# Scores of sixteen small heads as two half-array products, and a causal mask added in PSUM

## The chip, the cores and the metric

The kernel runs on one core of a Trainium2 chip. The metric is the device time of one execution in microseconds, as the median of the runs. The engines are called PE (TensorE, the matrix products), DVE (VectorE), ACT (ScalarE), POOL (GpSimd) and SP (SyncE, which issues DMAs). SBUF is the working memory with 128 partitions, and PSUM is the memory that PE writes its products to, here eight banks of 128 partitions by 512 float32 elements.

## The reference

The program is a decoder of four layers. Each layer has three blocks (self-attention, attention over a context, feed-forward), and each block is followed by `x = layernorm(x + block(x))`. x has 16 samples of 128 rows and 256 features. Five of the blocks are softmax attention with 16 heads of 16 features, and these are what the change touches. In short, for one sample:

```python
q, k, v = project(x or ctx)                      # 128 x 256 each, 16 heads of 16
scores = einsum("htd,hsd->hts", q, k) / 4        # 16 heads, 128 x 128
scores = where(causal, scores, -inf or -1e9)     # L1 self-attention and L3's first attention
scores = scores + attention_mask                 # L1 attention over the context
out = einsum("hts,hsd->htd", softmax(scores), v) # then an output projection, except in L3
```

The attention of layer 2 over the context has one key and value head that all sixteen query heads share, and no mask. The second attention of L3 has no mask either.

## The kernel before

One function, `attention_stage` (lines 213 to 578), is used five times. The table names the stages.

| stage | mask | keys | output projection |
|---|---|---|---|
| L1_attn | causal | own, with rotary tables | yes |
| L1_xattn | from a tensor, loaded by DMA | of the context | yes |
| L2_xattn | none | one shared head | yes |
| L3_self | causal | own | no |
| L3_cross | none | of the context | no |

A stage works in four turns of four samples. A turn projects q, k and v of its samples, and then goes through eight units. A unit j is one sample u = j // 2 and one half c = j % 2 of the features, which is eight heads. For each unit the following happens.

- POOL spreads the keys (`spread_unit`, line 300, or `recalled_keys`, line 305, in L2_xattn): it multiplies the 128 partitions of the unit's transposed keys, which are eight heads of 16 features, by a 0/1 table of head against partition. The result `km` has eight blocks of 128 partitions by 128 keys, and in each block only the 16 partitions of one head are not zero. There are two such buffers.
- PE multiplies the unit's transposed queries, as weights, by these blocks (`scores`, line 402): two float32 products of 128 rows by 512 columns into two PSUM banks. A float32 product is two passes in the trace, so a unit has four matmul records and four weight loads. There are two pairs of score banks, used in turn.
- DVE reads the scores. With a mask, it first writes scores * 1/4 + mask from PSUM to SBUF (line 545). Then it takes the maximum of each row and head (line 548) and subtracts it (line 549) into the buffer `pr`. Without a mask, the two last instructions read PSUM, and Exp applies the 1/4 as its scale.
- ACT takes Exp in place (line 493).
- PE turns the eight blocks of probabilities by products with the identity (`turn_probs`, line 422), ACT copies them to SBUF (line 490), and PE multiplies them by the values and a column of ones (`values`, line 414).
- After each second unit DVE divides by the sums (lines 553 and 556). In stages with an output projection PE turns the result (line 430), ACT moves it (line 501), PE projects (line 436), and DVE adds the residual and takes its statistics (lines 128 and 133). In L3's stages DVE adds a bias (line 560), the residual and the statistics itself.

The order is written out by hand. Each engine goes through steps j = 0 to 10 of a turn, and waits on semaphores that count upwards. PE at step j does the scores of unit j+1, the values of unit j-1, the turning of unit j, and, at some steps, the turning or projection of an output. ACT at step j copies the turned unit j-1 and takes Exp of unit j; the move of a turned output comes behind these. DVE at step j handles the scores of unit j, then, at even steps, the normalisation of a sample, for which it waits until PE has done the values of unit j-1, and the residual of the sample before. The scores of unit j+1 wait for the spread of unit j+1 and until DVE has subtracted in unit j-1. A spread waits until PE has used its buffer for the unit two before. At the end of a turn DVE normalises four samples (line 154), while POOL spreads the first keys of the next turn.

The first stage, `delta_stage`, uses only parts of PE's array in some products. Line 907 multiplies 64 partitions by 32 columns; its loop goes through four groups of 32 columns and, within each, through the lower and the upper 64 partitions. Line 938 has products of 32 partitions by 32 columns, and line 831 a product of one column on all 128 partitions, ahead of a change.

Of the kernel before, what the change touches and what calls it, by code (L numbers as in the profile page):

```python
# [18 lines left out]
BF16 = mybir.dt.bfloat16  # L19
U8 = mybir.dt.uint8  # L20
I32 = mybir.dt.int32
ALU = mybir.AluOpType
# [3 lines left out]
P = 128  # L26
# [70 lines left out]
def bc(ap, axis, n):  # L97

    ap = ap.unsqueeze(axis)
    shape = list(ap.shape)  # L100
    shape[axis] = n
    return ap.to_broadcast(shape)
# [110 lines left out]
def attention_stage(k, stage, src, dst, rope=False, cross=False, mask=None, affine=False, out_proj=True,  # L213
# [22 lines left out]
    half = [A(N) for _ in range(2)] if rope else None  # L236
    km = A(2, HH, P)
    va = A(TILES, H, DH + 1)
# [11 lines left out]
    UNITS = TILES * C  # L250
    STEPS = range(UNITS + 3)
    S_BANK, T_BANK, O_BANK, Y_BANK = 0, 4, 6, 7

# [8 lines left out]
    with nc.Block() as block:  # L262
# [17 lines left out]
        def _(pool):  # L280
            k.wait_weights(pool, stage)
            pool.memset(va[:, :, :, DH:DH + 1], 1.0).then_inc(ones_set, 1)

# [11 lines left out]
            def spread_unit(g, j):  # L295
                u, c = divmod(j, C)
                if j >= 2:
                    pool.wait_ge(scores_ready, g * UNITS + j - 1)
                keys = kT[:, c, u * P:(u + 1) * P]
                pool.tensor_tensor(km[:, j % 2, :, :], bc(keys, 1, HH), bc(w.heads, 2, P), ALU.mult  # L300
                                   ).then_inc(keys_spread, 1)

            def recalled_keys(g, u):
                keys = k.Y[:, bass.ds(g * TILES + u, 1), 0:P].rearrange("p a t -> p (a t)")
                pool.tensor_tensor(km[:, u % 2, :, :], bc(keys, 1, HH), bc(w.heads, 2, P), ALU.mult
                                   ).then_inc(keys_spread, 1)
# [46 lines left out]
        def _(pe):  # L353
# [33 lines left out]
            def units(g, more):  # L387
                def scores(j):
# [9 lines left out]
                    if j >= 2:  # L398
                        pe.wait_ge(shifted, g * UNITS + j - 1)
                    out = s_psum(j)  # L400
                    for b in range(2):
                        mm = nc.tensor.matmul(out[:, b * 4:b * 4 + 4, :], qT[:, c, u * P:(u + 1) * P],  # L402
                                              km[:, at % 2, b * 4:b * 4 + 4, :], start=True, stop=True)
                    mm.then_inc(scores_ready, 1)
# [59 lines left out]
        def _(act):  # L464
# [21 lines left out]
            def units(g, more):  # L486
                for j in STEPS:
# [3 lines left out]
                    if j < UNITS:  # L491
                        act.wait_ge(shifted, g * UNITS + j + 1)
                        nc.scalar.activation(pr[:, j % 2, :, :], pr[:, j % 2, :, :], ACT.Exp,  # L493
                                             scale=1.0 if mask else DH ** -0.5).then_inc(probs_ready, 1)
                    if more and j == UNITS + 1:
# [18 lines left out]
        def _(dve):  # L514
# [15 lines left out]
            def turn(g, chain, more):  # L530
                for j in STEPS:
                    if j < UNITS:
# [4 lines left out]
                        s = s_psum(j)  # L537
                        if mask:
                            if mask == "batch":
                                if j == 0:  # L540
                                    dve.wait_ge(mask_loaded, (g + 1) * 16)
                                m = mk[:, j // C, :]
                            else:
                                m = w.causal
                            chain(dve.scalar_tensor_tensor(out=pr[:, j % 2, :, :], in0=s, scalar=DH ** -0.5,
                                                           in1=bc(m, 1, HH), op0=ALU.mult, op1=ALU.add))
                            s = pr[:, j % 2, :, :]
# [23 lines left out]

            per = UNITS * (2 if mask else 1) + TILES * (1 if out_proj else 2) + norm.chained()
            norm.open(dve)
# [2623 lines left out]
def heads_mask():  # L3197
    return (np.arange(P)[:, None] // DH == np.arange(HH)[None, :]).astype(np.float32)

# [325 lines left out]
```

## Time and profile before

| | |
|---|---|
| median of 3 runs (5760.74 to 5765.56) | 5760.74 us |
| the profiled execution | 5752.95 us |
| its span in the trace | 5751.2 us |
| PE busy | 4003.0 us, 70% |
| DVE busy | 3546.3 us, 62% |
| ACT busy | 1289.1 us, 22% |
| POOL busy | 1073.6 us, 19% |

The busy times are of the whole program of fifteen stages. The rows further down are of one execution. A matmul's start is recorded and its end is modelled, so the distance between starts says more than the duration. The trace also gives the clock granted to TensorE as a share of 2.4 GHz, which at any one time is 0.5 or 1.

### The profile page before, as it was taken

The page shows a single profiled execution, that of the slowest core. Times are in us where ns is not written, and L with a number is a line of the kernel's source. Part 1 is how long each engine was busy: PE and PEld are TensorE (multiplying, and loading weights), DVE is VectorE, ACT ScalarE, POOL GpSimd, SP SyncE. Part 2 cuts the span into 40 slices and gives each one's busy share as a digit, 9 for nine tenths or more (in the row PEclk, how much of TensorE's full clock was granted, in tenths as well). Part 3 has the DMA queues.
Part 4 walks back from the last instruction along what each step waited for, and adds up shares of the span by engine and source line. Part 5 has one row for each costly group of instructions (what it writes and reads, how often), then busy time and mean ns, then how long its engine had stood idle before and what let it go on. Part 6 is the DMA issues. An engine that isn't in the chain of part 4 may idle for free. (4 is left out here: it accounts for less than half of the span.)

```text
span 5751.2 us, 124731 instructions
## 1 busy us (share of the span) xinstructions
PE 4003.0 (70%) x49763; PEld 2790.3 (49%) x49763; DVE 3546.3 (62%) x9363; ACT 1289.1 (22%) x2427; POOL 1073.6 (19%) x1120
## 2 busy tenths in 40 slices
PE   2676667666776754958777547757855777886897
PEld 1455555555555534745555324435532555554554
DVE  6989898889889641035544548872444454434445
ACT  1222222222222211312222311102333222321111
POOL 1322232223222132032222000000100122211000
PEclk7888888888888886978877755557866887887999
DMA  1011111110011002720000000000000000000000
GB/s 55 21 32 27 27 23 32 23 31 23 22 32 27 24 9 110 284 79 0 0 35 7 13 3 0 0 11 30 0 6 5 5 0 25 8 1 6 15 18 26
DMA packets 65147, 157.37 MB, mean 27 GB/s; under 512 B 7024, under 2 KB 54128, under 8 KB 60656
## 3 DMA queue, kind: packets, MB, share of 16 engines
q1 hardware_dynamic: 63088, 145.74, 8.3%
q8 instruction: 384, 6.29, 0.5%
q0 software_dynamic: 1536, 4.20, 0.2%
q14 instruction: 139, 1.14, 0.1%
HBM read 138.37 MB, written 11.53 MB: 26 GB/s over the span
## 5 line engine op out<-in xcount | busy, mean ns | idle before, releaser
L754 POOL TENSOR_TENSOR weights<-weights,arena 128x64 f32<-128x64 f32 x512 | 395.1, 793 | 1043.4 <-DVE arena L1272 1043.3
L144 POOL TENSOR_TENSOR arena<-arena,eps 128x4 f32<-128x4 f32 (+2 forms) x76 | 16.1, 212 | 2281.6 <-DVE arena L139 2281.6
L1322 DVE TENSOR_TENSOR arena<-arena 128x120 f32<-128x120 f32 (+27 forms) x1888 | 396.5, 250 | 4.3 <-DVE arena L1315 2.7
L1315 DVE TENSOR_TENSOR arena<-arena 128x120 f32<-128x120 f32 (+27 forms) x1888 | 388.4, 244 | 6.3 <-DVE arena L1322 2.8
L831 PE MATMUL psum<-arena 128*32 128x1 bf16 x639 | 114.2, 179 | 389.7 <-DVE arena L1284 307.8
L402 PE MATMUL psum<-arena 128*128 128x512 f32 x640 | 356.2, 690 | 16.8 <-ACT arena L482 11.2
L422 PE MATMUL psum<-ident,arena 128*128 128x128 f32 x1280 | 219.1, 327 | 210.6 <-ACT arena L493 210.6
L414 PEld LDWEIGHTS psum<-arena 128*128 128x128 f32 x2048 | 284.4, 217 | 101.0 <-issue 60.6
L300 POOL TENSOR_TENSOR arena<-arena,weights 128x1024 f32<-128x1024 f32 x128 | 242.3, 1900 | 405.3 <-PE psum L402 340.2
L831 PEld LDWEIGHTS psum<-arena 128*32 128x32 bf16 x639 | 60.3, 94 | 524.7 <-DVE arena L1284 270.9
L414 PE MATMUL psum<-arena 128*128 128x17 f32 x2048 | 276.5, 279 | 33.4 <-ACT arena L490 33.4
L1603 PE MATMUL psum<-arena 128*128 128x512 f32 x576 | 260.0, 597 | 50.5 <-DVE Y L1667 35.8
L422 PEld LDWEIGHTS psum<-ident,arena 128*128 128x128 f32 x1280 | 180.0, 172 | 232.8 <-ACT arena L493 232.6
L938 PE MATMUL psum<-arena 32*32 32x64 f32 x12288 | 265.1, 227 | 20.8 <-issue 20.1
L553 DVE RECIPROCAL arena<-psum 128x16 f32<-128x16 f32 x80 | 20.6, 257 | 388.2 <-PE psum L414 388.2
L907 PE MATMUL psum<-arena 64*32 64x64 f32 (+3 forms) x8192 | 236.4, 371 | 29.5 <-issue 29.5
L1284 DVE TENSOR_TENSOR arena<-psum,arena 128x640 f32<-128x640 f32 x256 | 196.3, 806 | 95.9 <-PE psum L907 78.4
L938 PEld LDWEIGHTS psum<-arena 32*32 32x32 f32 x12288 | 224.6, 112 | 48.9 <-issue 30.8
L493 ACT ACTIVATE arena<-arena 128x1024 f32<-128x1024 f32 x160 | 169.7, 1061 | 350.5 <-DVE arena L549 349.6
L490 ACT COPY arena<-psum 128x1024 f32<-128x1024 f32 x160 | 162.1, 1013 | 311.8 <-PE psum L422 311.8
L1272 DVE TENSOR_TENSOR_SCAN arena<-weights 128x320 f32<-128x320 f32 x256 | 214.6, 838 | 2.6 <-issue 2.6
L907 PEld LDWEIGHTS psum<-arena 64*32 64x32 f32 x8192 | 167.9, 128 | 75.6 <-issue 52.6
(451 smaller groups left out, 8530.3 us busy)
## 6 DMA issues: line engine op xcount, KB each, us to landing
arena<-in_experts_L_ffn SPq DMA_DIRECT2D x23, 2180.0 KB, 8.4
weights<-L_decay_rows SPq DMA_DIRECT2D x256, 160.0 KB, 3.5
arena<-in_ctxT SPq DMA_DIRECT2D x16, 512.0 KB, 3.3
arena<-in_experts_L_ffn SPq DMA_DIRECT2D x18, 384.0 KB, 3.0
weights<-in_w_L_ffn SPq DMA_DIRECT2D x1, 3072.0 KB, 10.0
L_ffn_x_sorted<-arena SPq DMA_DIRECT2D x1, 2944.0 KB, 10.1
arena<-L_ffn_x_sorted SPq DMA_DIRECT2D x23, 128.0 KB, 7.9
L_ffn_y_sorted<-arena SPq DMA_DIRECT2D x23, 128.0 KB, 8.2
```

The costliest lines, as they stand in the source:

```text
L300: pool.tensor_tensor(km[:, j % 2, :, :], bc(keys, 1, HH), bc(w.heads, 2, P), ALU.mult).then_inc(keys_spread, 1)
L402: mm = nc.tensor.matmul(out[:, b * 4:b * 4 + 4, :], qT[:, c, u * P:(u + 1) * P], km[:, at % 2, b * 4:b * 4 + 4, :], start=True, stop=True)
L414: mm = nc.tensor.matmul(o_psum[:, c * HH + h, :], pT[:, j % 2, h, :], v, start=True, stop=True)
L422: mm = nc.tensor.transpose(pt_psum[:, h, :], pr[:, j % 2, h, :], k.ident[:, :])
L754: a = pool.tensor_tensor(blocks, bc(w.minus_eye, 1, 2), bc(beta[:, at, 2 * b:2 * b + 2], 2, Q), ALU.mult)
L907: mm = nc.tensor.matmul(out[:, :, off:off + P - Q * q], kq[heads, p % 2, j, 0, Q * q:Q * (q + 1)], kq[heads, p % 2, j, :, Q * q:P], start= ...
L938: mm = nc.tensor.matmul(ps[group(j), 2 + cc, i * DK:(i + 1) * DK], LB[hf][group(j), n, b, 0, at:at + Q], ur[group(j), n, earlier, :], star ...
L1272: dve.tensor_tensor_scan(decay[:, p % 2 * 2 + hh, :], rows[:, quad(cc, hh, mp), :], init[:, hh * 2 * SEG:(hh + 1) * 2 * SEG], 0.0, ALU.mul ...
L1284: dve.tensor_tensor(LB[hf][:, quad(cc, hh, mp), :, :, :], ps[:, 2 * hh:2 * hh + 2, 0:2 * SEG].rearrange("p b (k t) -> p b k t", t=SEG), bc ...
L1315: dve.tensor_tensor(part, bc(lanes[:, j + 1:, j], 2, n), bc(inv[:, j, cols], 1, below), ALU.mult).then_inc(s["links"], 1)
L1322: dve.tensor_tensor(inv[:, j + 1:, cols], inv[:, j + 1:, cols], part, ALU.add).then_inc(s["links"], 1)
L1603: mm = nc.tensor.matmul(ps[:, bank, :], W[s][name][:, c, f * P:(f + 1) * P], xT[:, g, c, :], start=(c == 0), stop=(c == C - 1))
```

## The change

A unit's eight heads are now laid on four key blocks instead of eight. The 0/1 table has four columns, and column h holds the heads h and h+4, so that a block holds one head in partitions 0 to 63 and another in partitions 64 to 127. The spread on POOL writes 512 elements a partition instead of 1024. The first score product of a unit uses the lower 64 partitions of queries and keys and gives heads 0 to 3; the second uses the upper 64 and gives heads 4 to 7. They go to the same two banks as before.

In the two causal stages the mask instruction on DVE is gone. Instead PE first multiplies the identity by the mask, both in bf16, into the two banks, and the score products are added to it there (`start=not causal`). The mask is of large negative numbers and zeros, added to the scores before the division by 4, and the division is now in Exp's scale there. The bf16 copies of the identity (all five stages) and of the mask (two stages) are made by POOL at the start of a stage, ahead of the memset of the ones and of the staging of x. The stage with the loaded mask keeps DVE's mask instruction.

```diff
-    km = A(2, HH, P)
+    km = A(2, HH // 2, P)
+    ident_h, causal_h = A(P, dtype=BF16), A(P, dtype=BF16)
...
+    causal, added = mask == "causal", mask == "batch"
...
             k.wait_weights(pool, stage)
+            pool.tensor_copy(ident_h, k.ident)
+            if causal:
+                pool.tensor_copy(causal_h, w.causal)
             pool.memset(va[:, :, :, DH:DH + 1], 1.0).then_inc(ones_set, 1)
...
-                pool.tensor_tensor(km[:, j % 2, :, :], bc(keys, 1, HH), bc(w.heads, 2, P), ALU.mult
+                pool.tensor_tensor(km[:, j % 2, :, :], bc(keys, 1, HH // 2), bc(w.heads, 2, P), ALU.mult
                                    ).then_inc(keys_spread, 1)
...
+                    for b in range(2 if causal else 0):
+                        nc.tensor.matmul(out[:, b * 4:b * 4 + 4, :], ident_h, bc(causal_h, 1, HH // 2),
+                                         start=True, stop=False)
                     for b in range(2):
-                        mm = nc.tensor.matmul(out[:, b * 4:b * 4 + 4, :], qT[:, c, u * P:(u + 1) * P],
-                                              km[:, at % 2, b * 4:b * 4 + 4, :], start=True, stop=True)
+                        rows = slice(b * P // 2, (b + 1) * P // 2)
+                        mm = nc.tensor.matmul(out[:, b * 4:b * 4 + 4, :], qT[rows, c, u * P:(u + 1) * P],
+                                              km[rows, at % 2, :, :], start=not causal, stop=True)
...
-                                             scale=1.0 if mask else DH ** -0.5).then_inc(probs_ready, 1)
+                                             scale=1.0 if added else DH ** -0.5).then_inc(probs_ready, 1)
...
-                        if mask:
-                            if mask == "batch":
-                                if j == 0:
-                                    dve.wait_ge(mask_loaded, (g + 1) * 16)
-                                m = mk[:, j // C, :]
-                            else:
-                                m = w.causal
+                        if added:
+                            if j == 0:
+                                dve.wait_ge(mask_loaded, (g + 1) * 16)
                             chain(dve.scalar_tensor_tensor(out=pr[:, j % 2, :, :], in0=s, scalar=DH ** -0.5,
-                                                           in1=bc(m, 1, HH), op0=ALU.mult, op1=ALU.add))
+                                                           in1=bc(mk[:, j // C, :], 1, HH), op0=ALU.mult, op1=ALU.add))
...
 def heads_mask():
-    return (np.arange(P)[:, None] // DH == np.arange(HH)[None, :]).astype(np.float32)
+    return (np.arange(P)[:, None] // DH % (HH // 2) == np.arange(HH // 2)[None, :]).astype(np.float32)
```

## Rows read from the trace of the kernel before

**Rows 1.** Stretches by stage: length, busy us (instructions) by engine, granted clock, DMA.

```profile
2527.82:2889.76 361.94, 287.15 (x1216) 197.57 (x1216) 191.84 (x229) 86.60 (x115) 98.16 (x65) 0.81 0.01 4
2889.76:3220.94 331.18, 256.74 (x1152) 184.27 (x1152) 159.69 (x197) 93.49 (x128) 77.25 (x49) 0.80 0.05 18
3958.03:4219.37 261.34, 210.40 (x1056) 153.76 (x1056) 118.49 (x165) 79.56 (x112) 39.17 (x29) 0.84 0.03 12
4531.19:4845.22 314.03, 236.23 (x1056) 167.81 (x1056) 171.10 (x221) 85.45 (x96) 69.29 (x46) 0.79 0.01 2
4845.22:5126.10 280.88, 230.07 (x1056) 162.65 (x1056) 127.54 (x189) 84.95 (x96) 69.29 (x45) 0.81 0.04 17
```

**Rows 2.** Groups by line and shape: busy us, mean ns | idle before, releasers.

```profile
L402 PEld LDWEIGHTS psum<-arena 128*128 128x128 f32 x640 | 132.9, 227 | 137.3 <-issue 111.2 <-ACT arena L482 12.9 <-ACT arena L477 6.2
L549 DVE TENSOR_TENSOR arena<-arena 128x1024 f32<-128x1024 f32 x96 | 140.3, 1461 | 3.3
L549 DVE TENSOR_TENSOR arena<-psum,arena 128x1024 f32<-128x1024 f32 x64 | 78.3, 1224 | 2.2
```

**Rows 3.** Timeline of L3_self's last turn: start us, length us, engine, line [idle before].

```profile
4808.70 1.07 PE L422 MATMUL psum<-ident,arena 128*128 128x128 f32 x8
4809.61 1.88 PE L402 MATMUL psum<-arena 128*128 128x512 f32 x4
...
4811.02 1.22 DVE L545 SCALAR_TENSOR_TENSOR arena<-psum,weights 128x1024 f32<-128x1024 f32 x1
...
4814.79 1.06 ACT L493 ACTIVATE arena<-arena 128x1024 f32<-128x1024 f32 x1 [3.97 <-DVE arena L549]
...
4815.90 1.82 PE L422 MATMUL psum<-ident,arena 128*128 128x128 f32 x8 [2.72 <-ACT arena L493]
...
4817.52 2.88 PE L402 MATMUL psum<-arena 128*128 128x512 f32 x4
...
4820.23 1.85 PE L414 MATMUL psum<-arena 128*128 128x17 f32 x16
...
4823.79 0.43 DVE L133 BATCH_NORM_STATS2 arena<-arena 128x6 f32<-128x256 f32 x1
```

**Rows 4.** Timeline of PE: a turn's first scores and last projection, L1_attn, L2_xattn.

```profile
2726.90 1.98 PE L402 MATMUL psum<-arena 128*128 128x512 f32 x4 [0.68 <-ACT arena L482]
...
2794.50 2.07 PE L436 MATMUL psum<-weights,arena 128*128 128x256 f32 x4 [0.78 <-ACT arena L501]
...
4092.01 0.69 PE L402 MATMUL psum<-arena 128*128 128x512 f32 x1 [1.51 <-POOL arena L305]
...
4150.47 1.13 PE L436 MATMUL psum<-weights,arena 128*128 128x256 f32 x4 [0.60 <-ACT arena L501]
```

**Rows 5.** Timeline of POOL and DVE: L1_attn's addition, L1_xattn's subtraction, L2_xattn's normalisation.

```profile
2538.39 1.27 POOL L293 TENSOR_TENSOR arena<-arena 128x512 f32<-128x512 f32 x1 [7.48 <-DVE arena L525]
...
3090.61 1.90 POOL L300 TENSOR_TENSOR arena<-arena,weights 128x1024 f32<-128x1024 f32 x1 [2.43 <-PE psum L402]
3091.06 2.53 DVE L549 TENSOR_TENSOR arena<-arena 128x1024 f32<-128x1024 f32 x1
...
4154.51 3.80 POOL L305 TENSOR_TENSOR arena<-Y,weights 128x1024 f32<-128x1024 f32 x2
...
4154.58 5.00 DVE L154 TENSOR_SCALAR X<-arena 128x256 f32 x4 [1.40 <-POOL arena L146]
```

**Rows 6.** Stretch of 0.1 us, line 907 alone: PE, weight loads, granted clock.

```profile
1021.15:1021.25 0.10, 0.06 (x8) 0.06 (x14) 1.00 0.00 0
```

**Rows 7.** Timeline of PE in the first stage, from all rows to 32.

```profile
1007.52 0.18 PE L831 MATMUL psum<-arena 128*32 128x1 bf16 x1
1007.63 0.59 PE L938 MATMUL psum<-arena 32*32 32x64 f32 x27
```

**Rows 8.** Timeline of PE: values of L1_attn's last unit; bf16 products of L2_ffn.

```profile
2874.44 3.60 PE L414 MATMUL psum<-arena 128*128 128x17 f32 x16 [1.62 <-ACT arena L490]
...
4241.02 3.60 PE L2888 MATMUL psum<-arena 128*128 128x512 bf16 x8 [1.10 <-ACT arena L2912]
```

More of the change, by code:

```diff
@@ L304, in recalled_keys @@
                 keys = k.Y[:, bass.ds(g * TILES + u, 1), 0:P].rearrange("p a t -> p (a t)")
-                pool.tensor_tensor(km[:, u % 2, :, :], bc(keys, 1, HH), bc(w.heads, 2, P), ALU.mult
+                pool.tensor_tensor(km[:, u % 2, :, :], bc(keys, 1, HH // 2), bc(w.heads, 2, P), ALU.mult
                                    ).then_inc(keys_spread, 1)
@@ L570, in turn @@
                 chain.end()
-            per = UNITS * (2 if mask else 1) + TILES * (1 if out_proj else 2) + norm.chained()
+            per = UNITS * (2 if added else 1) + TILES * (1 if out_proj else 2) + norm.chained()
             norm.open(dve)
```

## The prediction

> **What bounds the kernel now.** First the table of stretches [rows 1]: the five stages that use the changed function take 362, 331, 261, 314 and 281 us, 1549 us of 5751; nothing else is touched. In none of them is an engine full: in L3_self PE is busy 236 of 314 us and DVE 171. So a chain across engines sets the pace, and the view to read is the order of time [rows 3]. It shows two units of L3_self's last turn. DVE works for 3.77 us on a unit's scores (mask from 4811.02, maximum, subtraction), ACT's Exp follows at 4814.79, PE turns the probabilities at 4815.90, then takes the score products of a later unit at 4817.52 because they stand next in its order, then the value products at 4820.23; DVE normalises and ends with the statistics at 4823.79 + 0.43, and only then starts the next unit's mask, 13.2 us after the first. The unit between runs beside this. So of every two units one DVE softmax and one set of score products lie on the chain. A turn has four such softmaxes (units 0, 3, 5, 7) and five such product sets (0, 2, 3, 5, 7). At a turn's start the set of unit 2 and that of unit 3 are both ahead of the normalisation, and units 1 and 2 are off the chain.
>
> Two more waits are seen. A subtraction on DVE that reads SBUF alone stretches to 2.53 us when a spread on POOL lies across its start, and ends 1.1 us after POOL does [rows 5]: the 96 of that form take 1461 ns in the mean against 1224 ns of the 64 that read PSUM, so 96 x 0.237 = 22.8 us of stalls [rows 2]. And L2_xattn's normalisation, four instructions, takes 5.00 us in front of the turn's first maximum because two spreads run at that time [rows 5].
>
> TensorE's clock moves between its two levels within a unit: eight turned blocks take 1.07 us at 2.4 GHz and 1.82 us right after PE had stood waiting, four score passes 1.88 and 2.88 us [rows 3], sixteen value products 1.85 us and, at 1.2 GHz throughout, 3.60 us [rows 3, 8].
>
> **DVE in the causal stages.** The mask instruction goes: 1.22 us and its wait, 1.26 us, on each of four softmaxes on the chain. The maximum and the subtraction then read PSUM; that form never stalls (1224 ns in the mean) [rows 2]. There is a stage that shows the outcome: L3_cross has the same projections, order and norm as L3_self and differs by having no mask and by one extra DMA. It takes 280.9 us against 314.0, so L3_self should gain **33 us** [rows 1], if its score products cost PE what they do now. For L1_attn the like stage is L2_xattn, which has the output projection and no mask: from the first score product of a turn to the last output projection 2794.50 - 2726.90 = 67.6 us against 4150.47 - 4092.01 = 58.5 us [rows 4]; 9.1 us by 4 turns is **37 us**. The stalls of L1_attn's subtractions are in this. That these differences exceed 4 x 1.26 = 5.0 us a turn is the clock: PE waits less for DVE and works more at the higher level.
>
> **The score products.** Now a unit has two products of 128 rows by 512 columns, each of two passes: four starts 0.43 us apart, 1.72 us and a tail of 0.16 [rows 3]. After, one product uses partitions 0 to 63 and the other 64 to 127, on two banks. Products on parts of the array do run beside each other: in the first 0.06 us of a burst of line 907, whose products take 64 rows by 32 columns, eight are under way; four groups of columns alone would allow only four, so both row halves work [rows 6]. So two passes of time, 0.86 us, remain. Added is the change between whole and half array, twice a unit. The nearest rows are two starts 0.11 us apart, a product of one column on all rows and then one on 32 rows [rows 7]; so twice 0.11 at the least. At most a tail and an exposed weight load each time, 2 x (0.16 + 0.23) = 0.78 [rows 2, 3]. I take 0.4, as the load here is four times as wide as in the row: 1.26 us instead of 1.72, 0.46 saved at the high clock (0.15 to 0.64).
>
> In the causal stages two bf16 products stand before them: eight such take 3.60 us at the low clock, 0.42 each, so 0.21 each at the high one [rows 8]. 0.43 + 0.86 + 0.4 = 1.69 us against 1.72: **nothing**, which is what the comparison above needs. (With 0.78 it would be 0.35 us worse, 5 sets x 8 turns = 14 us.)
>
> Against it, a page of the Trainium skill, "TensorEngine Tiling (Array Packing)", section "Tiling Modes", says that a change of tiling mode, not of the tile alone, drains TensorE. Rows 7 show a change that costs little, behind a product of one column; behind 512 columns no row here shows it. By that rule the upper price holds.
>
> What the 0.46 us is worth: the value products also wait for ACT's copy, which takes about 1 us after the turning, and in stages with an output projection ACT first moves a turned block; there only the sets at the turn's start pay fully. L1_xattn: three sets by 0.46 and two by 0.3, 2.0 us a turn, **8 us**. L2_xattn: three by 0.46 less what ACT covers, 1.0 us a turn, **4 us**. L3_cross: 5 x 0.46 x 4 = 9 us, of which I keep **4**, because PE will wait about as much longer for DVE, and the clock falls behind such waits.
>
> **The spreads on POOL.** 1024 elements take 1.90 us; 512, by an addition of that size on POOL, 1.27 us [rows 5]; bounds 0.95 (half) and 1.90. Products hardly wait for them, but stalls shrink: L1_xattn has a third of the 22.8 us, 7.6, and loses about **6**; L2_xattn's normalisation ends some 1.3 us earlier in three turns, **4 us**.
>
> **Added copies.** POOL makes a bf16 identity in five stages and a bf16 mask in two, ahead of the staging of x for which PE waits; 128 columns each. Bounds 0 and 1.27 us [rows 5]; by the size I take 0.3, 7 x 0.3 = **2 us lost**, nothing hides it. Exp's scale costs nothing, it is an operand of the same instruction.
>
> Sum: 33 + 37 + 8 + 4 + 4 + 6 + 4 - 2 = 94 us. The profiled execution took 5752.95 us (span 5751.2), after it 5659; the median of the three runs is 5760.74, 7.8 higher, so I forecast **5667 us**.
>
> **Rivals.**
> (a) The halves don't run beside each other. Nothing in the trace shows two products with all 128 columns do. Then a set costs 1.72 + 0.4, with the mask 2.55. Causal: 0.83 x 5 x 8 = 33 us off the 70; other stages: 0.4 x 5 x 12 = 24 us lost in place of 16 gained; copies and POOL as above. 70 - 33 - 24 + 10 - 2 = 21 us gained: 5740.
> (b) Drains at the upper price: 14 us lost in the causal stages and two thirds of the 16 in the others: 94 - 14 - 11 = 69, 5692.
> (c) The clock takes back the gain of the three stages without a causal mask: PE's shorter work leaves longer waits, and turning goes from 1.07 to 1.82 us [rows 3]. If one more turning and part of one score set per turn fall to the low level, some 2 us by 12 turns, 24 us: 94 - 24 = 70, 5691. For it: PE waited 2.7 us just before the slow turning of rows 3. Against it: the five stages differ much in their waits and yet have granted clocks of 0.79 to 0.84 [rows 1].
> (d) The clock rises further in the causal stages than in the like ones, as PE's wait before the units' turning shrinks: another 4 us a turn over 8 turns, 32 us: 5635.
> (e) Slower than before: halves of the array keep the clock at 1.2 GHz through the units of all five stages. Values would cost 1.75 us more and turning 0.75 more [rows 3, 8], on five value sets and five turnings of each turn, 12.5 us by 20 turns: 250 us against the 94, 5917. It decides from 38% of that. Against it: the first stage runs on 32- and 64-row products, and the stretch of rows 6 has a granted clock of 1.00.
>
> **How the numbers follow.** Forecast 0.55, (a) 0.12, (b) 0.12, (c) 0.10, (d) 0.07, (e) 0.04. The range takes in (b), (c) and (d), and the bounds of the copies and spreads, and stops short of (a) and (e), which hold 0.16: 5615 to 5720. A difference under 0.2%, 11.5 us, can't be told from no change. Only (e) is slower, with 0.01 for it in part; between it and (a) a mixture could end near the old time: faster 0.91, same 0.04, slower 0.05.
>
> **What would show it.** Right: L3_self near 281 us and L1_attn near 325; the line of the scores with four matmuls in two pairs, each pair started within some 10 ns; the four plus the two bf16 ones in about 1.7 us at the high clock; no DVE subtraction over 1.3 us in the causal stages; spreads at about 1.2 us. Wrong in the products: four starts 0.43 us apart, (a). Wrong in the drains: a gap over 0.3 us between a set and the weight loads beside it, (b). Wrong in the clock: a granted clock under 0.75 in L1_xattn, L2_xattn or L3_cross, where it is 0.80, 0.84 and 0.81, (c), or in all five, (e). The prediction is wrong as a whole if L3_self stays above 300 us.

## The result and the profile after

The kernel after takes 5742.27 us (median of 20 runs, 5724.27 to 5782.17), the one before 5763.23 us beside it (20 runs, 5757.81 to 5769.54). The ratio is 0.9969, with a 95% interval of 0.9956 to 0.9982. It is faster by 21 us (0.3%), less than a quarter of the 94 us that were forecast, and lies outside the forecast's range of 5615 to 5720.

The table of stretches of the kernel after, for the five stages in the order of [rows 1]: length, busy us (instructions) of PE, weight loads, DVE, ACT and POOL, granted clock, DMA share, GB/s.

```profile
2538.35:2844.51 306.16, 258.61 (x1280) 172.05 (x1280) 141.55 (x197) 86.24 (x115) 71.23 (x68) 0.88 0.01 4
2844.51:3185.43 340.92, 275.96 (x1152) 199.88 (x1152) 150.46 (x197) 93.67 (x129) 51.11 (x52) 0.68 0.05 18
3921.97:4207.63 285.66, 236.13 (x1056) 174.01 (x1056) 113.63 (x166) 79.66 (x113) 25.52 (x30) 0.69 0.03 11
4517.85:4808.16 290.31, 240.48 (x1120) 163.15 (x1120) 126.87 (x189) 84.98 (x96) 42.53 (x48) 0.76 0.01 3
4808.16:5104.53 296.37, 248.41 (x1056) 175.79 (x1056) 126.86 (x189) 84.99 (x96) 42.17 (x47) 0.68 0.04 16
```

The two causal stages (first and fourth line) became 55.8 and 23.7 us shorter than in [rows 1], 79.5 together. The other three became 9.7, 24.3 and 15.5 us longer, 49.5 together, and their granted clock fell from 0.80, 0.84 and 0.81 to 0.68, 0.69 and 0.68. PE has less to do in them and is busy longer: 236.13 us in place of 210.40 in L2_xattn, with as many instructions.

The edits themselves did what they say. From the groups by line and shape (busy us, mean ns, idle before, releasers):

```profile
L554 DVE TENSOR_TENSOR arena<-arena 128x1024 f32<-128x1024 f32 x32 | 39.2, 1225 | 1.1
L305 POOL TENSOR_TENSOR arena<-arena,weights 128x512 f32<-128x512 f32 x128 | 133.7, 1050 | 446.3 <-PE psum L411 380.2 <-ACT arena L486 65.6 <-POOL arena L298 0.5
```

Of the 96 subtractions that read SBUF alone [rows 2] the 32 of L1_xattn are left, and none stalls (1225 ns in the mean, from 1461). A spread takes 1.05 us in place of 1.90 [rows 5]. The timeline of PE in L1_attn shows two sets of score products with their mask products, at the high clock:

```profile
2782.80 0.59 PE L407 MATMUL psum<-arena 128*128 128x512 bf16 x2 [0.77 <-ACT arena L491]
2783.32 1.13 PE L411 MATMUL psum<-arena 64*128 64x512 f32 x4
2784.39 0.60 PE L407 MATMUL psum<-arena 128*128 128x512 bf16 x2
```

A set with its mask is 2784.39 - 2782.80 = 1.59 us, of which the four half-array passes take 1.07. That the halves run beside each other is seen in a stretch of 0.1 us that begins just ahead of a set in L3_cross: two matmuls have started in it.

```profile
4911.95:4912.05 0.10, 0.06 (x2) 1.00 0.00 0
```

What became of the time in L3_cross is told by its groups by line, of PE alone. Before:

```profile
L414 PE MATMUL psum<-arena 128*128 128x17 f32 x512 | 72.6, 286 | 9.0 <-ACT arena L490 9.0
L402 PE MATMUL psum<-arena 128*128 128x512 f32 x128 | 69.6, 678 | 2.8 <-ACT arena L482 2.8
L422 PE MATMUL psum<-ident,arena 128*128 128x128 f32 x256 | 40.2, 307 | 25.4 <-ACT arena L493 25.4
```

And after:

```profile
L423 PE MATMUL psum<-arena 128*128 128x17 f32 x512 | 91.0, 325 | 9.6 <-ACT arena L499 9.0
L431 PE MATMUL psum<-ident,arena 128*128 128x128 f32 x256 | 52.9, 375 | 21.7 <-ACT arena L502 21.7
L411 PE MATMUL psum<-arena 64*128 64x512 f32 x128 | 51.0, 896 | 2.8 <-ACT arena L491 2.8
```

The score products give 18.6 us back. The values and the turning, which nobody touched, cost 18.4 and 12.7 us more. PE doesn't wait longer before the turning, it waits 3.7 us less. (In L1_xattn that wait went from 52.5 to 42.9 us, in L2_xattn from 27.8 to 29.4.) So the loss isn't a new wait; it is the same work at the lower clock. Where that happens is plain in the timeline of PE in this stage:

```profile
4917.21 1.97 PE L431 MATMUL psum<-ident,arena 128*128 128x128 f32 x8 [2.02 <-ACT arena L502]
4919.11 2.08 PE L411 MATMUL psum<-arena 64*128 64x512 f32 x4
4921.12 3.60 PE L423 MATMUL psum<-arena 128*128 128x17 f32 x16
4924.55 1.95 PE L431 MATMUL psum<-ident,arena 128*128 128x128 f32 x8
4926.43 2.08 PE L411 MATMUL psum<-arena 64*128 64x512 f32 x4
4928.44 3.60 PE L423 MATMUL psum<-arena 128*128 128x17 f32 x16
```

and in its table of stretches of 4 us (length, PE busy, granted clock, DMA):

```profile
4918.00:4922.00 4.00, 4.00 (x15) 0.50 0.00 0
4922.00:4926.00 4.00, 4.00 (x20) 0.50 0.00 0
...
4934.00:4938.00 4.00, 4.00 (x15) 0.50 0.00 0
```

Behind a wait of 2.02 us PE works for over 20 us without a pause, and the clock stays at 1.2 GHz all the time. The turning at 4917.21 is that of unit 3 of a turn. Before, the turning of unit 3 stands behind waits of 1.47 to 1.74 us. In one of the four turns the same order of work ran at 2.4 GHz there:

```profile
5019.05 1.09 PE L422 MATMUL psum<-ident,arena 128*128 128x128 f32 x8 [1.74 <-ACT arena L493]
5019.98 1.88 PE L402 MATMUL psum<-arena 128*128 128x512 f32 x4
5021.70 1.85 PE L414 MATMUL psum<-arena 128*128 128x17 f32 x16
5023.40 1.07 PE L422 MATMUL psum<-ident,arena 128*128 128x128 f32 x8
```

In the other three the clock fell there too, but for about one score set only, as it did behind unit 5 of this turn:

```profile
5030.06 1.09 PE L422 MATMUL psum<-ident,arena 128*128 128x128 f32 x8 [2.17 <-ACT arena L493]
5030.98 3.46 PE L402 MATMUL psum<-arena 128*128 128x512 f32 x4
5034.24 2.01 PE L414 MATMUL psum<-arena 128*128 128x17 f32 x16
5036.10 1.07 PE L422 MATMUL psum<-ident,arena 128*128 128x128 f32 x8
```

So the clock fell before the change as well, and came back sooner. The next turning, that of unit 4, took 1.07 us in all four turns before and 1.95 in all four after.

### The profile page after: what moved, and what is told of

Read it like the earlier page. It is cut to its first block and busy times, and to the rows that moved or that the text cites. A ratio compares the mean times of both kernels' runs of the same rounds, so it can differ in the third digit from the quotient of the medians.

```text
span 5731.1 us, 124882 instructions
## 1 busy us (share of the span) xinstructions
PE 4043.4 (71%) x49891; PEld 2806.6 (49%) x49891; DVE 3438.7 (60%) x9299; ACT 1289.1 (22%) x2427; POOL 954.7 (17%) x1127
## 5 line engine op out<-in xcount | busy, mean ns | idle before, releaser
L423 PEld LDWEIGHTS psum<-arena 128*128 128x128 f32 x2048 | 319.2, 245 | 152.4 <-ACT arena L499 100.0
L423 PE MATMUL psum<-arena 128*128 128x17 f32 x2048 | 331.6, 308 | 34.3 <-ACT arena L499 32.8
L431 PE MATMUL psum<-ident,arena 128*128 128x128 f32 x1280 | 244.1, 353 | 141.9 <-ACT arena L502 141.9
L1608 PE MATMUL psum<-arena 128*128 128x512 f32 x576 | 260.5, 598 | 50.5 <-DVE Y L1672 35.8
L431 PEld LDWEIGHTS psum<-ident,arena 128*128 128x128 f32 x1280 | 205.9, 191 | 163.2 <-ACT arena L502 162.8
L553 DVE TENSOR_REDUCE arena<-psum 128x8 f32<-128x1024 f32 x128 | 156.2, 1221 | 152.8 <-PE psum L411 148.4
L411 PE MATMUL psum<-arena 64*128 64x512 f32 x640 | 230.7, 811 | 8.4 <-ACT arena L491 5.6
```

Of the source, the lines that this page charges most:

```text
L411: mm = nc.tensor.matmul(out[:, b * 4:b * 4 + 4, :], qT[rows, c, u * P:(u + 1) * P], km[rows, at % 2, :, :], start=not causal, stop=True)
L423: mm = nc.tensor.matmul(o_psum[:, c * HH + h, :], pT[:, j % 2, h, :], v, start=True, stop=True)
L431: mm = nc.tensor.transpose(pt_psum[:, h, :], pr[:, j % 2, h, :], k.ident[:, :])
L1608: mm = nc.tensor.matmul(ps[:, bank, :], W[s][name][:, c, f * P:(f + 1) * P], xT[:, g, c, :], start=(c == 0), stop=(c == C - 1))
```

## The experiments

Two theories stood at the start. A: the clock falls because PE has less to do in each set of scores, whatever shape the products have. B: it falls because of the half-array products themselves. (In the expectation of e1, A still has PE waiting longer; the waits above did not grow by more than 1.6 us in a stage.) The table has every run: us of the five stages in the profiled execution, median, and ratio to the kernel before, run beside it. A stage's time is that of one execution.

| | L1_attn | L1_xattn | L2_xattn | L3_self | L3_cross | median | ratio, 95% |
|---|---|---|---|---|---|---|---|
| before | 361.9 | 331.3 | 261.3 | 314.0 | 280.9 | 5763 | |
| after | 306.2 | 340.9 | 285.7 | 290.3 | 296.4 | 5742 | 0.9956 to 0.9982 |
| e1_full_elsewhere | 329.0 | 333.3 | 261.1 | 293.0 | 278.1 | 5712 | 0.9903 to 0.9936 |
| e2_mask_only | 318.3 | 333.0 | 261.1 | 286.2 | 278.5 | 5688 | 0.9859 to 0.9892 |
| e3_twice | 329.0 | 332.6 | 264.7 | 290.4 | 282.6 | 5710 | 0.9880 to 0.9923 |
| e4_zero_mask | 311.8 | 319.3 | 254.1 | 293.1 | 289.9 | 5691 | 0.9863 to 0.9905 |
| e5_mixed | 321.5 | 319.3 | 254.1 | 285.1 | 275.7 | 5667 | 0.9821 to 0.9855 |
| e6_fill | 310.8 | 346.9 | 261.1 | 295.3 | 271.0 | 5697 | 0.9848 to 0.9907 |
| e7_mixed_fill | 319.7 | 317.0 | 249.4 | 275.1 | 270.3 | 5639 | 0.9774 to 0.9807 |
| e8_half_columns | 360.8 | 336.0 | 279.2 | 314.0 | 287.9 | 5790 | 1.0035 to 1.0070 |
| e9_zero_fill | 306.8 | 313.1 | 249.4 | 261.3 | 262.4 | 5607 | 0.9726 to 0.9758 |
| e10_fill_48 | 318.4 | 292.1 | 261.1 | 298.5 | 271.0 | 5657 | 0.9809 to 0.9842 |
| e11_mixed_fill_32 | 313.3 | 295.2 | 246.8 | 276.2 | 262.4 | 5592 | 0.9694 to 0.9727 |
| e12_after_fill_48 | 305.1 | 294.1 | 252.4 | 270.1 | 258.4 | 5592 | 0.9693 to 0.9725 |
| e13_zero_fill_32_48 | 299.3 | 291.2 | 246.7 | 264.3 | 262.0 | 5580 | 0.9673 to 0.9705 |
| e14_before_fill_48 | 327.9 | 305.7 | 256.9 | 282.1 | 273.3 | 5651 | 0.9799 to 0.9831 |
| e15_mask_fill_48 | 326.6 | 301.1 | 256.9 | 286.2 | 273.3 | 5644 | 0.9783 to 0.9815 |

**Parts of the change.** e1 goes back to whole-array products and wide spreads in the stages without a causal mask, e2 in all five (`HB = HH`). The edit of e1, in part:

```diff
+    HB = HH // 2 if causal else HH
-    km = A(2, HH // 2, P)
+    km = A(2, HB, P)
...
-                        rows = slice(b * P // 2, (b + 1) * P // 2)
+                        rows = slice(b * P // 2, (b + 1) * P // 2) if HB < HH else slice(0, P)
+                        blocks = slice(0, 4) if HB < HH else slice(b * 4, b * 4 + 4)
```

> The half-array products only in the two causal stages; the other three stages go back to eight key blocks and products of all 128 rows. Theory A (the clock falls because PE's shorter sets leave it waiting longer) and theory B (the clock falls because of the half-array products themselves) both expect the three stages back at about 331, 261 and 281 us with a granted clock of 0.80 or more, the causal ones as in the changed kernel (306 and 290), and 5690 us in all (5670 to 5705). If the loss of the three stages lies in something else of the change (the copies, the code), they stay near 341, 286 and 296 and the whole near 5740.

> Only the mask's part of the change: the mask is added in PSUM by the bf16 product, and all stages keep eight key blocks and products of all rows. Theory A: a causal set costs 0.46 us more than with halves, on five sets of eight turns, 18 us more than the run with halves in the causal stages alone: about 5708. Theory B: without half-array products the clock of L3_self rises from 0.76 and the stage gets shorter than 290 us in spite of the longer sets: 5690 or less.

Without half-array products the three stages are back at their old times, so these products and their spreads are what cost them the 49.5 us. e1 lies 7 us above its range, because L1_attn, whose code it doesn't touch, took 329 us in place of 306. The mask product alone is worth 43.7 and 27.9 us in the causal stages, 71.5 in all, against 70 forecast, and that is more than the whole gain: e2 is faster than the kernel after by 54 us.

In the causal stages e2 came out as B expected, with L3_self at 286 us and a clock of 0.84, and not at A's 5708 us. Six runs have the causal code of the kernel after (after, e1, e3, e4, e6, e10): L1_attn took 306 to 329 us in them, 318 in the mean, and L3_self 290 to 299, 293 in the mean. With whole-array products (e2, e5) the means are 320 and 286. So without filling the halves give no clear gain in L1_attn and cost L3_self some 8 us.

**A against B.** e3 issues each half-array set twice in the three stages, so that the shape stays and PE's work grows.

```diff
-                    for b in range(2):
+                    for b in (0, 1) if causal else (0, 1, 0, 1):
```

> In the three stages without a causal mask each pair of half-array products is issued twice, so a set again takes about 1.9 us of PE, with nothing but half-array work in it. Theory A: PE waits as little as before the change, so the granted clock of the three stages is back at 0.78 or more and their times within 8 us of 331, 261 and 281; the whole near 5700. Theory B: the clock stays at 0.70 or less and the stages get longer than in the changed kernel, by 5 us or more each; the whole 5755 to 5775.

e8 turns it round: the kernel before, with whole-array products, but in the three stages each covers 256 columns.

```diff
+                        n = 4 if mask == "causal" else 2
...
-                        mm = nc.tensor.matmul(out[:, b * 4:b * 4 + 4, :], qT[:, c, u * P:(u + 1) * P],
-                                              km[:, at % 2, b * 4:b * 4 + 4, :], start=True, stop=True)
+                        mm = nc.tensor.matmul(out[:, b * 4:b * 4 + n, :], qT[:, c, u * P:(u + 1) * P],
+                                              km[:, at % 2, b * 4:b * 4 + n, :], start=True, stop=True)
```

> The kernel before, but in the three stages without a causal mask each score product has 256 columns instead of 512; the scores of the other four heads of eight are left as they stand in PSUM. So a set takes 0.86 us of PE, on the whole array, with no half and no change of mode. Theory A: the clock falls below 0.75 there and the stages are not shorter than before, 331, 261 and 281 us or more, although half of the score products are gone; the whole at 5755 or more. Theory B: nothing is on half the array, so the clock stays at 0.80 or more and each stage gains 5 to 10 us: 5730 to 5748.

L3_cross in the table of stretches, of e3:

```profile
4801.41:5083.96 282.55, 231.46 (x1184) 154.39 (x1184) 126.85 (x189) 84.93 (x96) 42.34 (x47) 0.84 0.05 17
```

and of e8:

```profile
4869.20:5157.07 287.87, 241.22 (x1056) 201.40 (x1056) 126.84 (x189) 84.97 (x96) 69.34 (x46) 0.67 0.04 16
```

Twice the half-array products bring the clock to 0.84 and the stage to 283 us; half the columns of whole-array products take it to 0.67. B falls in the three stages: the shape isn't the cause there. e8 does half of the score work of three stages, and leaves the scores of the other four heads of a unit as they stand in PSUM; it is slower than the kernel before, 5790 against 5763 us.

**Longer sets.** e4 adds a product with a zero mask to the half-array sets of the three stages, as the causal stages have one with theirs. e5 takes it in L1_xattn and L2_xattn only, and whole-array products in the three others.

```diff
-                    for b in range(2 if causal else 0):
+                    for b in range(2):
...
-                                              km[rows, at % 2, :, :], start=not causal, stop=True)
+                                              km[rows, at % 2, :, :], start=False, stop=True)
```

> In the three stages without a causal mask the two bf16 products on the whole array stand before the halves too, with a mask of zeros, as in the causal stages. A set then takes 1.6 us of PE instead of 1.2, about what it took before the change. Theory A: the granted clock is back at 0.78 or more in the three stages, and the whole comes to 5690 to 5705. Theory B: the halves are still there, so the clock lies between, 0.70 to 0.77, and the whole at 5710 to 5740.

> Each stage with the form that was shortest in the profiles so far: causal stages with the mask product and products of all rows (318 and 286 us), L1_xattn and L2_xattn with a zero mask product and halves (319 and 254), L3_cross as before the change (278). Theory A (what PE has to do per unit keeps the clock up; too little lets it fall): the stages repeat these times, so 5688 - 14 - 7 = 5667 us (5655 to 5680). Rival: the single profiles differ by chance and the two changed stages return to 333 and 261: 5685 to 5695.

The added product computes nothing, and L1_xattn falls from 341 to 319 us, L2_xattn from 286 to 254. L3_cross only comes to 290 at a clock of 0.75, where B had expected it, and L3_self takes as long with the same sets; e5 leaves L3_cross whole-array and gets 5667. Added work on PE pays, as A says, but sets of one length don't act alike in all stages.

**Filled waits.** Does the wait of PE ahead of a turning matter as well? e6 is the kernel after with 16 bf16 products of 128 columns, whose result nobody reads, ahead of the turning of units 0, 3, 5 and 7 in the three stages, the places of the softmaxes on the chain. e7 is e5 with them in all five. e9 is e4 with them in all five. e10 is e6 with 48 in L1_xattn, e11 is e7 with 32.

```diff
+                def fill(n):
+                    for _ in range(n):
+                        nc.tensor.matmul(ps[:, O_BANK, 3 * P:4 * P], ident_h, ident_h, start=True, stop=True)
...
                 def turn_probs(j):
+                    if not causal and j in (0, 3, 5, 7):
+                        fill(16)
```

> The changed kernel, and in the three stages without a causal mask PE does 16 bf16 products of 128 columns, whose result nobody reads, before it turns the probabilities of units 0, 3, 5 and 7, where it waits for Exp. Theory A: the waits are where PE does too little, so the granted clock of the three stages is at 0.80 or more and they take no longer than 331, 261 and 281 us, rather 5 to 10 us less; the whole 5665 to 5700. Rival C: the clock falls because of the small gaps that shorter sets leave in the run of units, and not in these waits: 0.72 or less, and the whole at 5740 or more.

> The kernel with a form chosen for each stage, with the same 16 unread products before units 0, 3, 5 and 7 in all five stages. Theory A: the granted clock rises to 0.88 or more in all five, turning and values after a wait run at the high level, and the whole is 15 to 40 us shorter than without: 5630 to 5655. Rival C: no gain, and the products delay PE where its wait is short, by 0.5 to 1 us, 10 to 20 us in all: 5675 to 5690.

> Zero-mask products and half-array products in the three stages without a causal mask, and the 16 unread products of e6 ahead of the turning of units 0, 3, 5 and 7 in all five stages. Theory A (what decides is how long PE works in a set and how long it waits before the turning): with sets of 1.6 us and filled waits the stages come out as the better of e4 and e7: L1_attn 306 to 320, L1_xattn 315 to 320, L2_xattn 248 to 255, L3_self 280 to 290, L3_cross 270 to 285, median 5620 to 5660. Rival C (sets of 1.6 us are too short in the two L3 stages whatever fills the waits): L3_self and L3_cross stay at 290 or more and below a granted clock of 0.78, median 5670 to 5700.

> As e6, with 48 instead of 16 unread products in L1_xattn alone, where e6 left waits of 1 to 2 us behind the 16. Theory A (PE's wait before the turning): L1_xattn falls from 347 to 333 us or less and its granted clock rises from 0.69 to 0.78 or more, median 5680 to 5690. Rival (the clock stays low because the score sets themselves are short, or PE is held up by the added products): L1_xattn 340 us or more, clock 0.72 or less, median 5692 or more.

> As e7, with 32 instead of 16 unread products at each of its places. Theory A (waits before the turning): what e7 left of low clock (0.81 in L1_xattn, 0.86 in L3_cross) rises, up to 10 us less than e7, 5628 to 5639. Rival (past the wait the added products only hold PE up): 16 x 0.053 us more at 80 places is 68 us of PE of which those not covered by a wait are lost, 5645 to 5690.

In e6 the filling gave L3_cross 25 us and L2_xattn 25, and nothing to L1_xattn (347 us). Its timeline of PE, here at unit 7 of a turn, suggests why:

```profile
3008.60 1.05 PE L430 MATMUL psum<-arena 128*128 128x128 bf16 x16
3012.49 1.97 PE L437 MATMUL psum<-ident,arena 128*128 128x128 f32 x8 [2.83 <-ACT arena L508]
```

The same place of that turn in e10:

```profile
3056.36 2.84 PE L430 MATMUL psum<-arena 128*128 128x128 bf16 x48
3060.25 1.09 PE L437 MATMUL psum<-ident,arena 128*128 128x128 f32 x8 [1.04 <-ACT arena L508]
```

Behind 16 products PE still waits 2.83 us, and the turning that follows takes 1.97 us; behind 48 it waits 1.04 us and the turning takes 1.09. Of the sixteen turnings of L1_xattn that stand behind a filling, eleven took over 1.9 us in e6, and none over 1.10 in e10. The wait just ahead doesn't decide alone: in e6 one took 1.10 us behind a wait of 3.17, and one 1.97 behind 0.59. L1_xattn falls to 292 us with the short sets as they are, and its granted clock rises from 0.69 to 0.91. The rival of e10, that short sets hold it down, falls. So does the rival of e9: with filled waits L3_self and L3_cross take 261 and 262 us with the same sets that took 293 and 290. In e11 the double filling didn't hold PE up on the whole; it gave 47 us more than e7, though not in L3_self (275 to 276 us). All three were better than the expectations of A.

A page of the Trainium skill, "TensorE: Matmul & The Clock Gate", section "HAM oscillation — how this bites in real kernels", describes a kernel whose bursts of matmuls are shorter than the waits between them, so that each burst begins at the low clock. The rows of e6 and e10 agree in part: 1.97 us behind the wait of 2.83, 1.09 behind that of 1.04. The rows of L3_cross after, at the low clock from 4918 to 4938 with no wait in between, show a loss that isn't in the waits alone.

**The worth of the change at a held clock.** e12 is the kernel after with 48 unread products in all five stages, e13 is e9 with 32, and 48 in L1_xattn. e14 is the kernel before with e12's filling, and the bf16 identity that it needs; e15 is e2 with it. The edit of e12 against e6:

```diff
-                    if not causal and j in (0, 3, 5, 7):
-                        fill(16)
+                    if j in (0, 3, 5, 7):
+                        fill(48)
```

> The change exactly as made, with 48 unread products of 128 bf16 columns ahead of the turning of units 0, 3, 5 and 7 in all five stages, and no zero-mask product. Theory A (the change is worth what was forecast as long as PE stays at its high level; the waits before the turning are what let it fall): L1_attn 305 to 313, L1_xattn 290 to 296, L2_xattn 245 to 255, L3_self 265 to 280, L3_cross 260 to 270, all clocks at 0.85 or more, median 5590 to 5625. Rival C (sets of 1.2 us need more work beside them than waits can take): L2_xattn and L3_cross stay at 0.82 or less and above 260 and 270, median 5640 or more.

> e9 with 32 unread products in place of 16, and 48 in L1_xattn. Theory A: L1_attn 300 to 306, L1_xattn 288 to 293, L2_xattn 246 to 249, the two L3 stages 255 to 262, median 5565 to 5590. Rival (past the wait the added products only hold PE up): the L3 stages come out above 265 and the median at 5600 or more.

> The kernel before, with the 48 unread products of e12 in all five stages. It tells how much of e12's 171 us is the change and how much the filled waits alone. If the forecast's terms hold at a held clock, the change is worth 70 us in the two causal stages and 26 in the others, 94 with the copies, so this kernel should take 5592 + 94 = 5686 us, with L1_attn near 340, L1_xattn 300 to 310, L2_xattn 254 to 260, L3_self near 305 and L3_cross 265 to 272. Rival 1 (the change is worth only its measured 18 us, the rest of e12 is the fill): 5610 to 5620. Rival 2 (the old kernel had little low clock to lose, so the fill is worth little to it): 5740 or more.

> The mask product with whole-array score products in all stages (e2), and the 48 unread products in all five. Against e14 it gives the mask product's worth at a held clock, against e12 that of the half-array products with their smaller spreads. By the forecast's terms: causal stages 70 us better than in e14; the other three equal to e14; e12 better than this by 8, 4 and 4 us of products and 10 of the spreads, about 26 us, so 5618. If half-array products are worth nothing even at a held clock: 5592 to 5600, with L3_cross at 258 to 262.

The five stages of e12 in the table of stretches:

```profile
2528.92:2834.04 305.12, 281.27 (x2048) 200.05 (x2048) 141.50 (x198) 86.05 (x115) 71.30 (x68) 0.96 0.01 4
2834.04:3128.10 294.06, 255.61 (x1920) 194.73 (x1920) 149.54 (x197) 94.28 (x129) 50.79 (x52) 0.91 0.06 21
3863.66:4116.07 252.41, 223.58 (x1824) 175.40 (x1824) 113.43 (x165) 79.58 (x113) 25.57 (x30) 0.91 0.03 13
4428.81:4698.87 270.06, 243.86 (x1888) 180.94 (x1888) 127.45 (x190) 84.70 (x96) 45.33 (x48) 0.92 0.01 3
4698.87:4957.28 258.41, 230.95 (x1824) 175.78 (x1824) 126.83 (x190) 84.70 (x96) 43.24 (x47) 0.92 0.05 18
```

Those of e14:

```profile
2528.58:2856.52 327.94, 294.88 (x1984) 214.52 (x1984) 191.94 (x229) 86.96 (x115) 98.41 (x67) 0.94 0.01 4
2856.52:3162.21 305.69, 272.72 (x1920) 207.77 (x1920) 159.78 (x198) 94.21 (x129) 77.59 (x52) 0.91 0.06 20
3899.23:4156.17 256.94, 231.90 (x1824) 181.05 (x1824) 118.61 (x165) 79.45 (x113) 39.30 (x30) 0.94 0.03 13
4468.97:4751.04 282.07, 246.91 (x1824) 189.08 (x1824) 173.03 (x221) 86.41 (x96) 71.66 (x46) 0.93 0.01 3
4751.04:5024.32 273.28, 247.11 (x1824) 191.07 (x1824) 129.44 (x190) 84.66 (x96) 71.98 (x47) 0.91 0.05 17
```

and L1_attn of e15:

```profile
2527.32:2853.90 326.58, 304.26 (x2048) 223.84 (x2048) 144.33 (x197) 86.26 (x115) 98.65 (x68) 0.93 0.01 4
```

The clock is now 0.91 to 0.96 in all stages of both kernels. The change as made takes 5592 us with the filling, the kernel before 5651: 59 us at the same filling, where it was worth 21 without. In the three stages it gains 11.6, 4.5 and 14.9 us, 31 together; the forecast had 8 + 4 + 4 of products and 10 of spreads, 26. In the causal ones it gains 22.8 and 12.0 us, 35 in place of 70. That half was not expected: e14 was to take 5686 us, and took 35 less, because the filling gives the causal stages of the old kernel 34 and 32 us.

The mask product alone, e15, gains nothing in the causal stages: against e14, L1_attn is 1.4 us shorter and L3_self 4.1 longer. It frees DVE, 192 to 144 us busy in L1_attn, but PE is busy 304 of 327 us there. Part of that is the filling, 45.5 us. The turning in L1_attn, of e14, e15 and e11:

```profile
L430 PE MATMUL psum<-ident,arena 128*128 128x128 f32 x256 | 34.5, 278 | 10.3 <-ACT arena L501 10.3
L439 PE MATMUL psum<-ident,arena 128*128 128x128 f32 x256 | 33.8, 275 | 0.0
L441 PE MATMUL psum<-ident,arena 128*128 128x128 f32 x256 | 34.1, 276 | 2.9 <-ACT arena L512 2.6
```

In e14 PE still waits 10.3 us there, in e15 not at all, so 48 products are more than the wait holds and keep PE from its turning. e11 has the causal stages of e15 with 32, and takes 313.3 and 276.2 us, 13 and 10 less. e12 is held up in the same way: with 16, 32 and 48 products the same L3_self takes 261, 264 and 270 us (e9, e13, e12). So half-array products, which relieve PE, are worth 21 and 16 us between e15 and e12, but 14 and 12 with 32 products (e11, e13) and 13 and 14 with 16 (e7, e9). The old kernel was run with 48 only. What it takes at its best filling, and so what the mask product is worth at a held clock, stays open. As 48 products use up PE's wait in e12 and e15 and not in e14, the 35 us of the causal stages may be too small for the change.

Without the filling it was the mask product that gave the 71.5 us, and the halves cost L3_self 8. So neither part of the change has a worth of its own: it depends on what PE's waits and clock leave for it. That in e2 the mask product raised the clock of L1_attn from 0.81 to 0.88 fits the forecast's reason, shorter waits of PE; no run separates it further.

e13 is the fastest, 5579.63 us (5568.06 to 5589.83), ratio 0.9689; e11 and e12 lie 12 us behind it, and the intervals still overlap.

## Why the prediction was wrong

- **The causal mask: right in sum.** 33 + 37 = 70 us were forecast from the like stages, 71.5 came with the mask product alone (e2), 79.5 in the profiled execution of the kernel after, and 65 in the mean of the six runs with its causal code. The two stages missed in opposite directions, so the close sum is partly luck: L1_attn gave 43.7 us (e2) and 44 (mean of six) for 37, L3_self 27.9 and 21 for 33. L3_self came to 290 us, not to 281. Of the 70 the forecast put 4 x 1.26 us in 8 turns, 40 us, down to DVE and the rest to the clock. e14 shows that filling PE's waits gives the same stages 34 + 32 = 66 us with the mask still on DVE; how the 71.5 us divide isn't shown.
- **The half-array set: right.** 1.17 to 1.25 us in L3_cross (the longest from 4911.99 to 4913.24) against 1.26, so it takes 0.31 to 0.39 us beyond its two passes of time of 0.86, where 0.4 was taken for the changes between whole and half array. Not all of that need be the change: the double set of e3 (4893.86 to 4895.78) takes 1.92 us, 0.20 beyond its 1.72. The rule that a change of tiling mode drains TensorE (the Trainium skill, "TensorEngine Tiling (Array Packing)", section "Tiling Modes") fits with a price, but not with the upper one of 0.78 us. The mask products come to 0.52 us against 0.43, the set with them to 1.59 against 1.69. Rivals (a) and (b) fall.
- **The spreads: 1.05 us against 1.27; the copies: 0.29 us each against 0.3;** the stalls of DVE are gone.
- **What the 0.46 us is worth: here it failed.** 8 + 4 + 4 us of products and 10 of spreads were to be gained in the three stages, and 49.5 us were lost. For L3_cross the forecast did say that the clock falls behind waits, and kept 4 of 9 us for it. It took the shorter set as a saving from which the clock takes a part. But the set was also the work by which PE kept its clock, in the values and turnings around it as well: a longer set gave the clock back in e3, a shorter one took it in e8. At 1.2 GHz sixteen values cost 1.75 us more and a turning 0.9, two to four times what the set saves. With filled waits the short sets kept a clock of 0.91 and more (e12), and there the three stages gained their 31 us. What in PE's work the clock answers to stays open.
- **Rival (c) named the clock, by another way, and was mis-sized.** Its way was longer waits of PE, and the waits before the turning did not grow by more than 1.6 us in a stage. Its sign, a granted clock under 0.75 in the three stages, came in all three (0.68, 0.69, 0.68). It was priced at 2 us a turn, from one turning and part of a set; measured are 49.5 + 26 = 75.5 us in 12 turns, 6.3 a turn. With that its time would have been 5667 + 75.5 = 5742. That this is the median measured is partly chance: in the profiled execution the causal stages gave 9.5 us more than forecast, and the first stage took 8 longer. What led to the low price and the chance of 0.10 was the argument that five stages with different waits have clocks of 0.79 to 0.84 [rows 1]: they all had sets of four passes of 512 columns, and this the change took away.
- **(e)** had that loss in all five stages by reason of the shape; e3 and e8 show that the shape isn't it, and the causal stages, whose mask products give PE work beside the halves, gained.
- **Beside the sum:** the first stage, which the change doesn't touch, took 1970.6 us before and 1978.4 after in the profiled executions, and 1964.8 in e5. Its code is the same in all; what moves it stays open.

## What to carry to other kernels

Where PE alternates between its two clocks, work taken from PE is not a saving by itself: before cutting matmul time, look in the timeline at how the untouched matmuls around it run at either level, and price their slow form for whole turns, not for one instruction. Try first whether unread products in PE's waits raise the granted clock, and try several numbers of them: here 48 gave the old kernel 108 us and the changed one 150, but more than the wait holds delays PE, and the clock alone doesn't show it (L3_self with 16 took 261 us at 0.89, with 48 270 us at 0.92). Only then measure an edit that moves work between engines, since its worth differs with the clock and with the engine that then sets the pace.

## What the runs showed of the hardware

- Less work made the kernel slower: half of the score columns in three stages, and 5790 in place of 5763 us (e8).
- A low spell can outlast the wait ahead of it: over 20 us of PE at work, at 1.2 GHz, between 4917 and 4938, behind a wait of 2.02 us.
- The same code has run at different granted clocks. L1_attn is the same in the kernel after, e1, e3, e4, e6 and e10, and took 306, 329, 329, 312, 311 and 318 us at 0.88, 0.81, 0.81, 0.87, 0.87 and 0.84. The runs of the kernel after lie up to 1.0% apart, those of the one before 0.2%. What chooses stays open.
- Two half-array products of 512 columns on the two row halves run beside each other: a set takes 1.17 to 1.25 us at the high clock, where two whole-array products take 1.72.
